# Norm's shift on ScalarE; B, C, dt and the mean projected with 49 columns as weights in two halves of the array

## The edit

The 81-column product with `xc` as weights becomes two. `raw_stats` now has 49 columns (B, C, dt once each, and the mean, padded to 64) as weights and `xc` as the moving operand; even tiles go to columns 0 to 63 of the array, odd ones to 64 to 127. ScalarE copies the 128x128 result between its two `Square` instructions. At t = 4 `raw_sums` turns it back and adds the two halves by one product with a 128x81 matrix `spread` of zeros and ones, ahead of `y_turn`. The shift (mean times reciprocal) moves from VectorE to ScalarE, as the first instruction of `normed`. The weights and `spread` are made at the start of the kernel.

```diff
 def raw_stats(k):
+    pe.wait_ge(kinds_set, 4)            # at k = -2
     for jh in range(NT):
-        mm = pe.matmul(o_ps[:, 0:KIND + 1], xc[:, jh, :], w_all[:, jh, :], start=(jh == 0), stop=(jh == NT - 1))
-    mm.then_inc(raw_full, 1)
+        col = 64 * (jh % 2)
+        mm = pe.matmul(o_ps[col:col + 64, P:P + TOK], w_kind[:, jh, :], xc[:, jh, :],
+                       start=(jh < 2), stop=(jh >= NT - 2), tile_position=(0, col))
+    mm.then_inc(kind_full, 1)
+
+def raw_sums(k):
+    if at(k, -2):
+        pe.wait_ge(spread_ready, 5)
+    pe.wait_ge(kind_out, k + 3)
+    pe.matmul(o_ps[:, 0:KIND + 1], by_kind[:, :], spread[:, :], start=True, stop=True).then_inc(raw_full, 1)
...
                     if t == 3 and front1:
                         x_transpose(k)
+                    if t == 4 and front2a:
+                        raw_sums(k)
                     if t == 4 and back:
                         y_turn(k - 1, 1)
...
 # ScalarE, tokens_out
                     act.activation(rem[h][:, :], x_tok[kp][h][:, :], ACT.Square, scale=DI ** -0.5,
                                    accum_out=square[:, h:h + 1]).then_inc(square_done, 1)
+                    if h == 0:
+                        act.wait_ge(kind_full, k + 3)
+                        act.activation(by_kind[:, :], o_ps[:, P:P + TOK], ACT.Copy).then_inc(kind_out, 1)
 # ScalarE, normed
+                act.wait_ge(rstd_ready, k + 3)
+                act.activation(shift[:, :], raw[:, KIND:KIND + 1], ACT.Copy, scale=rstd[:, :]).then_inc(shift_ready, 1)
                 act.wait_ge(shift_ready, k + 3)
 # VectorE, variance and its places
-                else:
-                    dve.wait_ge(rstd_ready, k + 3)
-                    dve.tensor_tensor(shift[:, :], raw[:, KIND:KIND + 1], rstd[:, :], ALU.mult).then_inc(shift_ready, 1)
...
-                if place == (8, 1):
-                    variance(k, 3)
 # VectorE, once at the start
+            dve.memset(w_kind[:, :, 48:64], 0.0).then_inc(kinds_set, 1)
+            dve.wait_ge(kinds_set, 1)
+            dve.memset(w_kind[:, :, 48:49], -1.0 / DI).then_inc(kinds_set, 1)
...
+                        dve.tensor_copy(w_kind[:, :, 0:2 * NS], w_all[:, :, 0:2 * NS]).then_inc(kinds_set, 1)
+                        dve.tensor_copy(w_kind[:, :, 2 * NS:3 * NS], w_all[:, :, 3 * NS:4 * NS]).then_inc(kinds_set, 1)
+                        for to, kind, wide in ((0, 0, 2 * NS), (2 * NS, NS, NS), (3 * NS, 2 * NS, NS), (4 * NS, 2 * NS, NS), (KIND, 3 * NS, 1)):
+                            dve.tensor_tensor(spread[:, to:to + wide], ident_s[:, kind:kind + wide],
+                                              ident_s[:, 64 + kind:64 + kind + wide], ALU.add).then_inc(spread_ready, 1)
```

More of the change, by code:

```diff
@@ L96, in build @@
         w_out_s = sb("w_out_s", [P, NT, DM])
-        w_all = sb("w_all", [P, NT, KIND + 1])
+        w_kind = sb("w_kind", [P, NT, 64])
+        spread = sb("spread", [P, KIND + 1])
         w_rows = sb("w_rows", [P, 2, KIND])
@@ L121, in build @@
         xc = sb("xc", [P, NT, TOK])
+        by_kind = sb("by_kind", [P, TOK])
         raw = sb("raw", [P, KIND + 1])
@@ L169, in build @@
         w_proj = gate[0][:, 0:6, :].rearrange("p a b -> p (a b)").rearrange("p (j s k) -> p j s k", j=NT, k=3)
+        w_all = gate[1][:, 0:5, :].rearrange("p a b -> p (a b)").rearrange("p (j k) -> p j k", j=NT)
         w_dtx_s = d_xn[1][0:NS, :, :]
@@ L181, in build @@
         taps_free, conv_step, conv_done = ([sem(f"{n}{q}") for q in range(2)] for n in ("taps_free", "conv_step", "conv_done"))
+        kind_full, kind_out, spread_ready, kinds_set = (sem(n) for n in ("kind_full", "kind_out", "spread_ready", "kinds_set"))
         raw_full, raw_out, tok_out, square_done, var_step, var_ready, std_ready, rstd_ready, shift_ready, bcd_step, bcd_ready = (
@@ L604, in chunk_one @@
                 raw_stats(-2)
+                raw_sums(-2)
                 pe.wait_ge(xt_ready, 2)
@@ L616, in chunk_two @@
                 raw_stats(-1)
+                raw_sums(-1)
                 x_transpose(-1)
@@ L1005, in _ @@
             dve.memset(eps[:, :], EPS)
-            dve.memset(w_all[:, :, KIND:KIND + 1], -1.0 / DI)
+            dve.memset(w_kind[:, :, 48:64], 0.0).then_inc(kinds_set, 1)
+            dve.wait_ge(kinds_set, 1)
+            dve.memset(w_kind[:, :, 48:49], -1.0 / DI).then_inc(kinds_set, 1)
             dve.memset(g[:, RING - 1, :], 0.0)
@@ L1043, in variance @@
                     dve.tensor_scalar(var[:, 1:2], var[:, 0:1], square[:, 1:2], 0.0, ALU.subtract, ALU.min).then_inc(var_ready, 1)
-                elif piece == 2:
+                else:
                     dve.wait_ge(std_ready, k + 3)
                     dve.reciprocal(rstd[:, :], std[:, :]).then_inc(rstd_ready, 1)
-                else:
-                    dve.wait_ge(rstd_ready, k + 3)
-                    dve.tensor_tensor(shift[:, :], raw[:, KIND:KIND + 1], rstd[:, :], ALU.mult).then_inc(shift_ready, 1)
             def project(k, kp, piece):
@@ L1060, in project @@
                     dve.wait_ge(bcd_step, k + 3)
+                    dve.wait_ge(rstd_ready, k + 3)
                     dve.scalar_tensor_tensor(out=bcd[kp][:, :], in0=bcd_part[:, :], scalar=rstd[:, :], in1=w_rows[:, 1, :],
@@ L1130, in one @@
                             last.then_inc(w_ready, 1)
+                        dve.wait_ge(w_ready, 1)
+                        dve.tensor_copy(w_kind[:, :, 0:2 * NS], w_all[:, :, 0:2 * NS]).then_inc(kinds_set, 1)
[3 more added lines that the diff above has]
+                                              ident_s[:, 64 + kind:64 + kind + wide], ALU.add).then_inc(spread_ready, 1)
                         dve.wait_ge(bias_ready, 1)
@@ L1139, in one @@
                         project(k, kp, 0)
-                        for piece in range(4):
+                        for piece in range(3):
                             variance(k, piece)
```

## The computation

```python
xr, gate = split(x @ W_in.T, 2);  xr = xr + cond[:, None, :]
xc = silu(causal_depthwise_conv4(xr) + b_conv)
mu, var = xc.mean(-1), xc.var(-1)
xn = (xc - mu) / sqrt(var + 1e-5) * ln_g + ln_b
Bm, Cm, dt = split(xn @ W_xproj.T, 3, axis=-1)          # 16 columns each
dt = tanh(dt @ W_dt.T + b_dt) * 0.01
Ad = 1 + dt * -tanh(A_log);  Bd = Bm * minimum(norm(xn), 1)
# 1024 steps:  h = clip(h * Ad + Bd x xn_t, -10, 10);  y_t = sum over the state of C_t * h
out = x + ((y + D * xn) * silu(gate)) @ W_out.T
```

## The kernel as it stood

| what | before |
|---|---|
| time, median of 3 runs | 1485.08 us (1484.06 to 1485.75) |
| profiled execution, its own time | 1485.92 us |
| its span in the profile | 1484.0 us |
| granted TensorE clock, mean | 0.976 of full speed |
| TensorE matmul busy | 1409.6 us (95%) |
| VectorE busy | 1344.6 us (91%) |
| ScalarE busy | 957.9 us (65%) |
| GpSimd busy | 1000.9 us (67%) |
| chain of waits: share by engine | TensorE 85%, VectorE 9%, ScalarE 2%, issue 2% |

### One profiled run, no edit

How to read it: one execution, slowest core, us unless ns; L and a number is a source line. 1 busy time by engine, 2 the same in 40 slices (tenths; PEclk the granted TensorE clock), 3 DMA queues, 4 the chain that set the end, 5 groups by cost and what they waited for, 6 DMA issues and landing times.

```text
span 1484.0 us, 30338 instructions
## 1 busy us (share of the span) xinstructions
PE 1409.6 (95%) x9696; PEld 861.2 (58%) x9696; DVE 1344.6 (91%) x2540; ACT 957.9 (65%) x2407; POOL 1000.9 (67%) x955
## 2 busy tenths in 40 slices
PE   6679999999999999999999999999999999998884
PEld 6555655566566655656655666665556666654331
DVE  5599999999999999999999999999999999999993
ACT  4776677766667677666767766677776666774100
POOL 2246777777778777777787777777777777775222
PEclk8899999999999999999999999999999999999997
DMA  6333233333323233333323333332333332323300
GB/s 209 66 60 62 57 63 63 81 69 71 80 62 65 63 75 72 68 80 65 66 63 71 75 70 76 71 64 64 66 80 67 73 78 61 64 56 72 73 15 21
DMA packets 155782, 103.07 MB, mean 69 GB/s; under 512 B 74736, under 2 KB 142576, under 8 KB 155520
## 3 DMA queue, kind: packets, MB, share of 16 engines
q1 hardware_dynamic: 155648, 101.34, 31.7%
HBM read 23.71 MB, written 8.39 MB: 22 GB/s over the span
## 4 chain that ended last, share of the span: by engine, by line
PE 85%; DVE 9%; ACT 2%; issue 2%; POOL 1%; DMA 0%; POOLq 0%; SPq 0%; DVEq 0%; ACTq 0%
PE b_bank L444 23%; PE y_ps L480 15%; PE o_ps L503 15%; PE xb L465 12%; PE a_bank L444 8%; DVE w L1169 5%; PE o_ps L517 4%; DVE g L1174 3%; PE a_bank L549 2%; PE o_ps L496 2%; PE b_bank L528 1%; PE a_bank L528 1%; PE a_bank L457 1%; ACT taps L776 1%; PE o_ps L579 0%
## 5 line engine op out<-in xcount | busy, mean ns | idle before, releaser
L1169 DVE SCALAR_TENSOR_TENSOR w<-g,par,xb 128x512 f32<-128x512 f32 x1024 | 764.7, 747 | 54.3 <-PE xb L465 16.4
L1174 DVE TENSOR_SCALAR g<-w 128x512 f32<-128x512 f32 x1024 | 478.0, 467 | 25.8
L444 PEld LDWEIGHTS b_bank<-x_t,w_in_s 128*128 128x128 f32 x2944 | 349.3, 192 | 88.1 <-issue 85.7
L444 PE MATMUL b_bank<-x_t,w_in_s 128*128 128x128 f32 x2944 | 386.2, 281 | 1.7 <-ACT taps L776 0.9
L480 PE MATMUL y_ps<-g,cw 128*32 128x512 f32 x2048 | 276.6, 612 | 3.6 <-DVE g L1174 3.4
L503 PE MATMUL o_ps<-w_out_s,yg 128*128 128x512 f32 x512 | 274.6, 631 | 3.4 <-POOL yg L1214 3.4
L776 ACT ACTIVATE taps<-b_bank,vec_s 128x128 f32<-128x128 f32 x960 | 254.9, 418 | 20.7 <-PE b_bank L444 20.6
L465 PE MATMUL xb<-xs,uw 64*128 64x512 bf16 x1024 | 225.1, 436 | 19.4 <-DVE w L1169 19.3
L465 PEld LDWEIGHTS xb<-xs,uw 64*128 64x128 bf16 x1024 | 73.3, 140 | 178.2 <-issue 80.8
L1205 POOL TENSOR_TENSOR y_sum<-y_sum,d_xn 128x512 f32<-128x512 f32 x64 | 94.3, 1473 | 115.1 <-DVE w L1169 94.0
L444 PEld LDWEIGHTS a_bank<-x_t,w_in_s 128*128 128x128 f32 x1024 | 126.5, 195 | 53.0 <-issue 50.3
(11 more groups left out here) (114 smaller groups left out, 1601.8 us busy)
## 6 DMA issues: line engine op xcount, KB each, us to landing
xs<-parts SPq DMA_DIRECT2D x512, 128.0 KB
x_in<-x_d SPq DMA_DIRECT2D x32, 256.0 KB
uw<-u_turned SPq DMA_DIRECT2D x512, 4.0 KB
x_res<-x_d SPq DMA_DIRECT2D x32, 256.0 KB
out_d<-o_sb SPq DMA_DIRECT2D x32, 256.0 KB
w_in_s<-w_in_d SPq DMA_DIRECT2D x4, 512.0 KB, 7.9
w_in_s<-w_in_d SPq DMA_DIRECT2D x1, 2048.0 KB, 15.6
w_out_s<-w_out_d SPq DMA_DIRECT2D x1, 2048.0 KB, 19.6
```

Of the source, the lines that this page charges most:

```text
L444: mm = pe.matmul(bank[:, TOK * s:TOK * s + TOK], w_in_s[:, c, col0 + chan(jh):col0 + chan(jh) + P], src[:, c, :], start=(c == 0), stop=(c ...
L1169: dve.scalar_tensor_tensor(out=w[:, :], in0=g[:, (t - 1) % RING, :], scalar=par[kp][:, 0, t:t + 1], in1=xb[t % XB][:, :], op0=ALU.mult, op ...
L1174: dve.tensor_scalar(g[:, t % RING, :], w[:, :], LIM, -LIM, ALU.min, ALU.max).then_inc(clipped, 1)
```

## Expected

TensorE's gapless program was taken as the bound, with VectorE almost full. Thirty chunks of -0.17 us give -5 us, and set-up and extra hand-over return about 1 us: forecast 1480 us, range 1464 to 1492 us.

## Measured

New time over old: 1.0171, so slower.

The kernel became slower: 1510.95 us (median of 4 runs, 1508.47 to 1513.07) against 1485.41 us before (4 runs), a ratio of 1.0171 with a 95% interval of 1.0159 to 1.0184, or 25.5 us.

The account below looks back on a forecast made before the run.

Parts of the forecast that it names:

- Inside a chunk TensorE's program sets the pace, VectorE is almost full.: Repeated chunks: TensorE runs without a gap and counts in full; VectorE waits up to 0.4 us per chunk for TensorE's xb.
- The product in two halves takes 1.00 us.: TensorE's new product: eight 128-column instructions per array half, side by side, 1.00 us against 1.94 for the old product.
- TensorE gains 0.14 to 0.2 us per chunk.: TensorE per chunk: product 1.00, summing product 0.24, round trip 0.56, together 1.80 against 1.94 us; 0.14 to 0.2 gained.
- VectorE waits some 0.8 us for raw.: VectorE's variance: raw follows the contraction, ready at about 697.4 instead of 696.35, so a wait of some 0.8 us.
- The shift's 1.25 us goes.: VectorE, per chunk: moving the shift to ScalarE removes its 1.25 us from VectorE.
- The sum.: VectorE ends 0.4 us to the good, off the bound; 30 chunks of -0.17 us give -5 us, about 1 returned.
- The rival to the slower side: ScalarE's late copy for x's transposes delays the next projection 0.3 us per chunk: 1489 us; slower by over 0.2%: 0.24.

## Review

### Why the prediction was wrong

It forecast 1480 us with a range up to 1492; the kernel takes 1510.95 us. The main cause of the 25.5 us is that the raw sums (the 81 columns of B, C, dt and the mean), which VectorE needs for the variance, became ready 1.6 us later in VectorE's program: 1.97 us after the start of the scan's step 5 instead of 0.38 us. The summing product stands behind the scan's contraction, and a round trip to ScalarE comes before and after it. With that one product moved ahead of the contraction, and nothing else changed, the kernel took 1481.74 us, a ratio of 0.9974 to the kernel before.

- **"Inside a chunk TensorE's program sets the pace, VectorE is almost full."** Right for the kernel before. With the shift off VectorE and GpSimd's colliding multiply cut to one column, VectorE's steps 8 and 9 shrank by 0.76 us together, and it only waited longer for TensorE (1.0 us at the worst instead of 0.4); the time was 1485.36 us, ratio 0.9995. After the change it no longer held: the chain of waits leaves TensorE after the summing product and comes back 17 us later, over VectorE's variance and steps, GpSimd's affine and a copy of ScalarE, at the product that turns B, C and dt. The prediction added up each engine alone and had no such loop.
- **"The product in two halves takes 1.00 us."** Right: 1.05 us on the chain, where the old one had 1.94. It moved 16 x 128 columns, which is twice the 1024 columns that two instructions of the output product (L503) move in 1.06 us, so the halves ran side by side. The Trainium skill, page "TensorEngine Tiling (Array Packing)", section "Key Properties", says that different tiles can load weights and multiply in parallel; the trace agrees with two halves.
- **"TensorE gains 0.14 to 0.2 us per chunk."** Wrong in sign: the stretch from the projection to the next input product grew from 4.24 to 4.53 us. The summing product with its round trip took 0.87 us from its start to the turn of y, near the 0.80 forecast. What was mis-sized is what the short product frees: the transposes of the next input start 1.22 us after it does, where they started 1.85 us after the old one, so 0.63 us was won and not 0.94, and at the contraction 0.58 (2.17 us after the product's start instead of 2.75); 0.87 - 0.58 is the 0.29 lost. Their bank is released by ScalarE behind its new copy of the halves, which itself waits for the product (the transposes' weight load names ScalarE's queue as its releaser, after 0.36 us), where the old transposes followed the product without a gap. The same mistake returned in a later estimate: I gave TensorE a program of 42.5 us once its wait was gone, and it measured 42.83. A second loss was not in the forecast at all: at the product that turns B, C and dt TensorE waits for ScalarE, and the stretch there grew from 1.11 to 1.65 us.
- **"VectorE waits some 0.8 us for raw."** This step failed, and it decides the sum. The wait was 1.25 us, and step 5 grew by 1.33 us. I had taken the old end of the contraction less the product's full gain of 0.94 us, and 0.28 us from there to the raw copy; the contraction ended only some 0.6 us sooner, and the copy followed 0.42 us after it.
- **"The shift's 1.25 us goes."** This failed as well. Step 8 lost 1.05 us and step 9 grew by 1.00. On its own the shift's move measured a ratio of 1.0002. Before, the shift ended 0.03 us after GpSimd's gate product, of 1.27 us, which it overlapped (702.40 and 702.37). Of its 32 instances the shortest took 0.15 us and the median 1.24, so most of it was waiting, by these ends for GpSimd. Taken away, the next instructions meet GpSimd instead: bcd takes 0.56 us instead of 0.29, and the clip 1.13 instead of 0.41. With GpSimd's multiply cut to one column, the clip was back at 0.42 us, so for the clip the cause is shown. The Trainium skill, page "SBUF — State Buffer", section "Who interferes with whom", says that a VectorE instruction with two inputs in SBUF contends with a GpSimd instruction that reads SBUF, and that in VectorE's two-port modes whoever issues first holds a shared pair of ports for the whole instruction and the other is blocked. The ends of these instructions, 0.03 to 0.28 us apart, agree; the ports themselves show in no run.
- **The sum.** VectorE was put at 0.45 us to the good, off the bound. The variance cost 0.53 us more than counted, step 9 1.00 us that was not counted, and the shift gave 0.20 us less: 1.28 us to the bad. The 0.38 us in which it used to wait for TensorE took up part, and 0.90 us is left. 30 x 0.90 is 27 us; the scan starts 1.9 us sooner.
- **The rival to the slower side**, 1489 us, had ScalarE's copy for the transposes hold up the next input product by 0.3 us. That did not happen: the copy ended at 708.59 and the input product followed the turn of y at 708.74 without a gap.

What stays open is how much of the loss is VectorE's wait and how much TensorE's two gaps. When the variance was moved one step later, the wait went and the time was still 1504.25 us: TensorE kept its 0.42 us gap ahead of the turn of y, its late banks cost VectorE 0.27 us, and ScalarE's late copy put GpSimd's sum on top of VectorE's clip (1.35 instead of 0.60 us). The gaps are not independent of each other. VectorE runs 1.28 us later from step 10 on, ScalarE's copy that TensorE waits for comes 1.29 us later after the long row of the projection (24.94 instead of 23.65 us), and both follow from the late raw sums; their shares were not parted.

### What to carry to other kernels

A product that is split into two with a copy between them is priced by its round trips and by where they stand in each fixed program: here a product made 0.89 us shorter, 30 times, cost 25.5 us of kernel, and the same instructions one place sooner saved 4 instead. When two engines are both nearly full, follow the new instant of every shared result into both programs, look at what the consumer does at that instant, and follow what it passes on until it comes back to the first engine. A one-column instruction that takes over 1 us, and in one place 0.15 us, is mostly waiting; here its removal handed 1.00 of 1.05 us on to its neighbours.

### What the runs showed of the hardware

The 128x512 clip, 0.41 to 0.43 us when alone, ended 0.28 us after the GpSimd instruction that overlapped its start, whatever length that gave it (1.13 and 1.35 us). Sixteen instructions with 64 columns of weights in two halves took 1.05 us on the chain, against 1.94 for sixteen with 128 columns, though they moved 128 columns each instead of 81; two instructions of 512 columns took 1.06 us. A matmul pair of 128x81, its 128x81 copy by ScalarE and the return to TensorE took 0.87 us.
